# Maxima split on GpSimd, expert weights loaded by SyncE, and two quads weighed together

### What is the reference?

```python
Q = (hs @ q_w + q_b).reshape(B, S, H, HD).transpose(0, 2, 1, 3)     # H = 16 heads
K = (hs @ k_w + k_b).reshape(B, S, H, KPH).transpose(0, 2, 1, 3)    # KPH = 8, S = 2048
V = (hs @ v_w + v_b).reshape(B, S, H, KPH).transpose(0, 2, 1, 3)
scores = jnp.einsum('bhsk,bhtk->bhst', Q[..., :KPH], K) / math.sqrt(KPH)
attn = jax.nn.softmax(scores, axis=-1)
ao = jnp.einsum('bhst,bhtv->bhsv', attn, V)
...
h1 = jnp.einsum('bsd,edf->ebsf', mla_out, w1) + b1[:, None, None, :]   # E = 8 experts
h2 = jnp.einsum('ebsf,efd->ebsd', h1, w2) + b2[:, None, None, :]
```

### What does the change do?

The three-way split of a head's maxima moves from VectorE to GpSimd, which does it ahead of the split of an expert's weights; VectorE then takes three maxima of the next head, before two, until it copies the turned rows. The weights' loads move from GpSimd's queue to SyncE's, into two buffers by turns. The stacked queries shrink from 16 slots to 4. The probability tiles grow from 8 to 10, and TensorE weighs two quads one behind the other every second quad.

```diff
-        qs = sb("qs", [P, H, ST], BF16)
+        qs = sb("qs", [P, KEY_SETS, ST], BF16)
...
-        w_in = sb("w_in", [P, FOUR, 512])
-        pt = sb("pt", [P, 2 * PARTIALS, ST])
+        w_in = sb("w_in", [P, 2, FOUR, 512])
+        pt = sb("pt", [P, PT, ST])
...
+            def load_weights(e):
+                if e >= 2:
+                    sp.wait_ge(w_split, (e - 1) * 2 * FOUR)
+                elif e == 1:
+                    sp.wait_ge(v_set, 2)
+                sp.dma_start(w_in[:, e % 2, 0:2, :], a["L0_ffn_w1"][e].rearrange("(c p) n -> p c n", p=P)).then_inc(w_ld[e % 2], 16)
+                sp.dma_start(w_in[:, e % 2, 2:4, :].rearrange("p i (j d) -> p (i j) d", d=D),
+                             a["L0_ffn_w2"][e].rearrange("(j p) d -> p j d", p=P)).then_inc(w_ld[e % 2], 16)
...
             for h in range(KEY_SETS):
-                sp.wait_ge(q_clear, 1 if h == 0 else 2)
                 load_stack(h)
+            load_weights(0)
             load_shift(0)
             for h in range(H):
                 if h % TG == TG - 1 and h // TG + 1 < GROUPS:
                     load_shift(h // TG + 1)
                 if h < EARLY_HEADS:
                     store_output(h)
                 if h + KEY_SETS < H:
                     load_stack(h + KEY_SETS)
+                if h < E - 1:
+                    load_weights(h + 1)
...
+            def split_weights(e):
+                pool.wait_ge(w_ld[e % 2], 32 * (e // 2 + 1))
...
+            def split_tops(g):
+                pool.wait_ge(tops_max, g + 1)
+                if g:
+                    pool.wait_ge(tops_turned, g)
+                pool.tensor_copy(top_parts[:, 0, :], top[:, g % 2, :]).then_inc(tops_split, 1)
...
+                pool.tensor_tensor(top_parts[:, 2, :], rest[:, :], top_parts[:, 1, :], ALU.subtract).then_inc(tops_ready, 1)
+            for g in range(GROUPS):
+                split_tops(g)
+                if g == 0:
+                    experts_constants(pool, a, ec)
+                elif g <= E:
+                    split_weights(g - 1)
...
-                for u in range(2 if g else 0, TG * UNITS):
+                for u in range(AFTER if g else 0, TG * UNITS):
                     maxima(first + u)
-                split_tops(g)
+                larger_tops(g)
                 if g < GROUPS - 1:
-                    for u in range(2):
+                    for u in range(AFTER):
                         maxima(first + TG * UNITS + u)
                 take_rows(g)
...
-                if r >= 2 * PARTIALS:
-                    s.wait_ge(av_quad, r // PARTIALS - 1)
-                s.activation(pt[:, r % (2 * PARTIALS), :], score_bank(r), ACT.Exp, scale=KPH ** -0.5).then_inc(exp_done, 1)
-                if r % KEY_TILES == PARTIALS - 1 and r >= KEY_TILES:
+                if r >= PT:
+                    s.wait_ge(av_quad, (r - PT) // PARTIALS + 1)
+                s.activation(pt[:, r % PT, :], score_bank(r), ACT.Exp, scale=KPH ** -0.5).then_inc(exp_done, 1)
+                if r % KEY_TILES == PARTIALS + 1 and r >= KEY_TILES:
                     take_output(r // KEY_TILES - 1)
...
-                if 0 < g <= GROUPS and at == 3:
+                if 0 < g <= GROUPS and at == 2 * AFTER - 1:
                     turn_tops(g - 1)
...
-                if k == 1:
+                if k == 2:
                     pe.wait_ge(av_clear, 1)
                     pe.wait_ge(v_set, 2)
-                if k:
+                if k and k % 2 == 0:
+                    weigh(k - 2)
                     weigh(k - 1)
...
+            weigh(H * QUADS - 2)
             sum_last(0)
             weigh(H * QUADS - 1)
```

More of the change, by code:

```diff
@@ L1026 @@
 KEY_SETS = 4
+AFTER = 3
+PT = 10
 FOUR = 4
@@ L1097, in softmax_attention_stage @@
         identb = sb("identb", [P, P], BF16)
-        w_in = sb("w_in", [P, FOUR, 512])
-        v_in = w_in[:, :, :].rearrange("p i (c n) -> p (i c) n", n=LAT)
-        pt = sb("pt", [P, 2 * PARTIALS, ST])
-        tops = sb("tops", [P, TG * NT, 2])
-        top = sb("top", [P, TG * NT])
+        w_in = sb("w_in", [P, 2, FOUR, 512])
+        v_in = w_in[:, 1, :, :].rearrange("p i (c n) -> p (i c) n", n=LAT)
+        pt = sb("pt", [P, PT, ST])
+        tops = sb("tops", [P, 2, NT, 2])
+        top, rest = sb("top", [P, 2, NT]), sb("rest", [P, NT])
         top_parts = sb("top_parts", [P, PARTS, TG * NT], BF16)
@@ L1107, in softmax_attention_stage @@
         den = ks[:, 0:2, :].bitcast(F32).rearrange("p i (c s) -> p (i c) s", s=ST)[0:EARLY, :, :]
-        num = w_in[0:EARLY, :, :]
+        num = w_in[0:EARLY, 0, :, :]
         pick = sb("pick", [P, VW])
@@ L1130, in softmax_attention_stage @@
         av_stored = [sem(f"av_stored{i}") for i in range(2)]
-        w_ld = sem("b_w_ld")
+        w_ld = [sem(f"b_w_ld{i}") for i in range(2)]
+        tops_max, tops_split = sem("tops_max"), sem("tops_split")
         w_split = sem("w_split")
@@ L1147, in load_stack @@
             def load_stack(h):
-                sp.dma_start(qs[0:STACK, h, :], scratch["q"][h * KPH:(h + 1) * KPH, :, :].rearrange("d j s -> (d j) s")
-                             .rearrange("(o r) s -> o r s", o=1).broadcast_to([PARTS, PARTS * KPH, ST])).then_inc(stack_ld[h], 16)
                 if h >= KEY_SETS:
                     sp.wait_ge(shifted_full, (h - KEY_SETS + 1) * KEY_TILES)
-                else:
+                sp.dma_start(qs[0:STACK, h % KEY_SETS, :], scratch["q"][h * KPH:(h + 1) * KPH, :, :].rearrange("d j s -> (d j) s")
+                             .rearrange("(o r) s -> o r s", o=1).broadcast_to([PARTS, PARTS * KPH, ST])).then_inc(stack_ld[h], 16)
+                if h < KEY_SETS:
                     sp.wait_ge(k_minus, h + 1)
@@ L1162, in load_shift @@
                 sp.wait_ge(rows_ready, g + 1)
-                sp.dma_start(qs[STACK:STACK + PARTS, g * TG:(g + 1) * TG, :].rearrange("r u (q s) -> r (u q) s", s=P),
+                sp.dma_start(qs[STACK:STACK + PARTS, g % KEY_SETS, :].rearrange("r (q s) -> r q s", s=P),
                              top_rows[:, g % 2, :]).then_inc(shift_ld[g % 2], 16)
@@ L1170, in store_output @@
                     sp.dma_start(scratch["av"][h, :, q, :], av_out[q * VM:q * VM + VW, h % 2, :]).then_inc(av_stored[h % 2], 16)
+            def load_weights(e):
[6 more added lines that the diff above has]
+                             a["L0_ffn_w2"][e].rearrange("(j p) d -> p j d", p=P)).then_inc(w_ld[e % 2], 16)
+            sp.wait_ge(q_clear, 1)
             for h in range(KEY_SETS):
-                sp.wait_ge(q_clear, 1 if h == 0 else 2)
                 load_stack(h)
+            load_weights(0)
             load_shift(0)
@@ L1209, in _ @@
                              v_in.rearrange("p c (h d) -> p (c h) d", d=KPH)).then_inc(v_set, 1)
[L1211 to L1220, removed]
+            def split_weights(e):
+                pool.wait_ge(w_ld[e % 2], 32 * (e // 2 + 1))
                 for u in range(FOUR):
                     w = w1[:, e, u, :, :] if u < 2 else w2[:, e, u - 2, :, :]
-                    pool.tensor_copy(w[:, 0, :], w_in[:, u, :]).then_inc(w_split, 1)
+                    pool.tensor_copy(w[:, 0, :], w_in[:, e % 2, u, :]).then_inc(w_split, 1)
                     pool.wait_ge(w_split, (e * FOUR + u) * 2 + 1)
-                    pool.tensor_tensor(w[:, 1, :], w_in[:, u, :], w[:, 0, :], ALU.subtract).then_inc(w_split, 1)
+                    pool.tensor_tensor(w[:, 1, :], w_in[:, e % 2, u, :], w[:, 0, :], ALU.subtract).then_inc(w_split, 1)
+            def split_tops(g):
[3 more added lines that the diff above has]
+                pool.tensor_copy(top_parts[:, 0, :], top[:, g % 2, :]).then_inc(tops_split, 1)
+                pool.wait_ge(tops_split, 3 * g + 1)
+                pool.tensor_tensor(rest[:, :], top[:, g % 2, :], top_parts[:, 0, :], ALU.subtract).then_inc(tops_split, 1)
+                pool.wait_ge(tops_split, 3 * g + 2)
+                pool.tensor_copy(top_parts[:, 1, :], rest[:, :]).then_inc(tops_split, 1)
+                pool.wait_ge(tops_split, 3 * g + 3)
+                pool.tensor_tensor(top_parts[:, 2, :], rest[:, :], top_parts[:, 1, :], ALU.subtract).then_inc(tops_ready, 1)
[5 more added lines that the diff above has]
+                    split_weights(g - 1)
             pool.wait_ge(num_ld, 16)
@@ L1235, in _ @@
         def _(v):
-            for heads in (slice(0, 1), slice(1, H)):
-                v.memset(qs[64:ROWS, heads, :].bitcast(F32), 0.0).then_inc(q_clear, 1)
+            v.memset(qs[64:ROWS, :, :].bitcast(F32), 0.0).then_inc(q_clear, 1)
             v.memset(AV[:, :], 0.0).then_inc(av_clear, 1)
@@ L1244, in maxima, with larger_tops @@
                 v.wait_ge(raw_full, u + 1)
-                v.tensor_reduce(tops[:, tile % (TG * NT), half:half + 1], S1[half][:, :], axis=AX.X, op=ALU.max)\
+                v.tensor_reduce(tops[:, tile // NT % 2, tile % NT, half:half + 1], S1[half][:, :], axis=AX.X, op=ALU.max)\
                  .then_inc(raw_taken, 1)
```

(11 more changed lines are left out.)

### Where does the old version spend its time?

The page is one execution under the profiler, slowest core; times in us unless marked ns, Lnnn a source line. Parts: engine busy times, 40 slices in busy tenths (PEclk is TensorE's granted clock), DMA queues, the critical chain, the costliest instruction groups (busy, mean ns, idle before and its releaser), DMA issues. The chain is left out here.

```text
span 895.1 us, 13450 instructions; the slowest of 8 cores (881.5 to 895.1 us)
## 1 busy us (share of the span) xinstructions
PE 805.5 (90%) x5316; PEld 567.8 (63%) x5316; DVE 541.8 (61%) x1040; ACT 357.6 (40%) x604; POOL 151.6 (17%) x177
## 2 busy tenths in 40 slices
PE   0899999999999999999998946887987999899896
PEld 0688878888888889898897931221221222278796
DVE  3743565554565454645435559878877888365456
ACT  1542153512275222634222220666665777632121
POOL 2541020000010000100001016356473000100001
PEclk9999999999999999999999975899989999979998
DMA  7420000000020000100000015532423010300000
GB/s 200 102 72 1 1 31 18 1 1 1 13 66 1 1 1 1 36 19 1 1 1 1 30 47 120 69 115 70 132 68 87 25 40 22 85 1 1 1 1 24
DMA packets 20507, 33.79 MB, mean 38 GB/s; under 512 B 7884, under 2 KB 13668, under 8 KB 20092
## 3 DMA queue, kind: packets, MB, share of 16 engines
q0 software_dynamic: 4672, 16.44, 6.8%
q1 hardware_dynamic: 14108, 16.42, 6.7%
q10 hardware_dynamic: 1664, 0.07, 0.2%
HBM read 28.30 MB, written 4.57 MB: 37 GB/s over the span
## 5 line engine op out<-in xcount | busy, mean ns | idle before, releaser
L1245 DVE TENSOR_REDUCE tops<-raw 128x1 f32<-128x1024 f32 x128 | 150.8, 1218 | 32.6 <-PE raw L1350 32.5
L1332 ACT ACTIVATE pt<-shifted 128x512 f32<-128x512 f32 x244 | 134.9, 598 | 85.2 <-PE shifted L1378 84.5
L1350 PE MATMUL raw<-ks,qs 96*128 96x512 bf16 x256 | 95.6, 423 | 13.9 <-DMA ks<-k_parts 11.2
L1378 PE MATMUL shifted<-qs,ks 96*128 96x512 bf16 x244 | 97.1, 403 | 5.1 <-DMA qs<-top_rows 4.1
L1378 PEld LDWEIGHTS shifted<-qs,ks 96*128 96x128 bf16 x244 | 23.8, 100 | 105.4 <-ACT pt L1332 72.0
L841 PE MATMUL num_den<-vt,work 128*128 128x65 f32 x512 | 71.1, 262 | 0.0
L1389 PE MATMUL av<-pt,v_all 128*9 128x512 f32 x512 | 70.4, 622 | 0.1
L841 PEld LDWEIGHTS num_den<-vt,work 128*128 128x128 f32 x512 | 67.3, 192 | 0.0
L731 PE MATMUL upd<-wo,work 128*128 128x256 f32 x256 | 58.0, 379 | 0.8 <-ACT work L655 0.8
L838 PE MATMUL num_den<-state,qT 128*128 128x130 f32 x256 | 55.4, 298 | 1.0 <-ACT work L674 1.0
L392 DVE TENSOR_TENSOR work<-kq,causal 128x512 f32<-128x512 f32 x64 | 41.1, 684 | 20.9 <-PE kq L802 20.9
(11 more groups left out here) (221 smaller groups left out, 1432.6 us busy)
## 6 DMA issues: line engine op xcount, KB each, us to landing
w_in<-in_L_ffn_w POOLq DMA_DIRECT2D x16, 512.0 KB, 5.0
ks<-k_parts SPq DMA_DIRECT2D x16, 288.0 KB
x<-in_x POOLq DMA_DIRECT2D x4, 512.0 KB, 4.5
x<-in_L_attn_Wf POOLq DMA_DIRECT2D x4, 512.0 KB, 4.3
x_norm<-in_x POOLq DMA_DIRECT2D x3, 512.0 KB, 5.2
k_parts<-parts SPq DMA_DIRECT2D x12, 128.0 KB, 2.3
qs<-q_parts SPq DMA_DIRECT2D x16, 72.0 KB
kT<-in_L_attn_Wk SPq DMA_DIRECT2D x1, 1024.0 KB, 10.1
```

What stands on the lines that cost most here:

```text
L1245: v.tensor_reduce(tops[:, tile % (TG * NT), half:half + 1], S1[half][:, :], axis=AX.X, op=ALU.max)\
L1332: s.activation(pt[:, r % (2 * PARTIALS), :], score_bank(r), ACT.Exp, scale=KPH ** -0.5).then_inc(exp_done, 1)
L1350: last = pe.matmul(S1[unit % 2][:, part * 512:(part + 1) * 512], qs[0:ROWS, h, tile * P:(tile + 1) * P], ks[0:ROWS, h % KEY_SETS, quarter ...
L1378: pe.matmul(score_bank(r), ks[0:ROWS, h % KEY_SETS, c * P:(c + 1) * P], qs[0:ROWS, h, :], start=True, stop=True).then_inc(shifted_full, 1)
```

### What were the times without the change?

| what | before |
|---|---|
| median of 3 runs | 901.74 us |
| the runs | 899.15 to 933.98 us |
| span of the profiled execution, its slowest core (core 7) | 895.1 us |
| spans of the 8 cores | 881.5 to 895.1 us |
| busy: PE / DVE / ACT / POOL | 805.5 / 541.8 / 357.6 / 151.6 us |
| `raw` matmuls, L1350 | 256, 95.6 us busy |
| `shifted` matmuls, L1378 | 244 recorded, 97.1 us busy |
| weighting matmuls, L1389 | 512, 70.4 us busy |
| TensorE waiting for the turned maxima, 500 to 720 us | 17.4 us in 10 waits |

### What did the forecast say?

Seven heads were bound by a loop through rows landing behind the weights, near 15.5 us each. Terms: -1 us there, first head gaining 3.7 less 2, pairing +4.7; about +2, so 903 us, range 888 to 920.

### Faster or slower?

The kernel now needs 4.1% more time.

| what | before | after |
|---|---|---|
| median | 898.78 us (6 runs) | 937.64 us (6 runs) |
| ratio to before, 95% interval | | 1.0411 (1.0386 to 1.0436) |
| span of the profiled execution (after: its own time 936.01 us) | 895.1 us | 934.3 us |
| heads while experts are loaded, mean (core 7; core 3) | 15.60 us | 19.50 us |
| heads with no weights in flight | 11.87 us | 12.85 us |

A forecast was written before the change was run, and what follows sets the result against it.

The forecast's parts named there:

- The wait for VectorE's six small steps: In eight heads with weights splitting, TensorE's 3.7 us wait a head should vanish: 30 us, if nothing replaces it.
- Rows issued behind the megabyte: On SyncE's queue, maxima rows follow the weight loads and land some 10.5 to 12 us after the output was taken.
- The next output is taken six score tiles later: After the rows land, TensorE needs 4.4 us to the next output, giving 15 to 16.5 us a head.
- the seven heads of "near 15.5 us": Seven heads with weights loading were to stay near 15.5 us each, changing the total by -1 us.
- The prediction's rival: Rows behind weights plus halved clock after each wait: seven heads 18 us, +17 with the rest, 923 us; no separate chance.
- GpSimd's order is a second loop: GpSimd, in order, makes the maxima wait for the previous expert: a loop over two heads, estimated at 29.7 us.
- a gain of 3.7 less 2: First head: gains 3.7 us, less 2 for the constants now waited for ahead of its maxima.
- Pairing costs 0.3 us a head and 2 us at the end: Paired weighting makes ScalarE wait, two tiles free: +0.3 us on nine heads and 2 at the end, +4.7.
- Why the rows are late: In the heads with weights, the maxima's rows were taken as issued behind the megabyte of weights, landing 10.5 to 12 us after output.

### Why was the prediction wrong?

The forecast was no change, 903 us, with a range to 920; measured were 937.64 us and a ratio of 1.0411. The main cause is the order of the transfers: SyncE issues a megabyte of expert weights right ahead of the 3 KB rows of maxima that TensorE needs next, the rows arrive with the weights, and TensorE stands idle until then. With the weights issued behind the rows, and nothing else changed, the ratio fell to 0.9954, some 41 us. The pairing makes each of these waits dearer: with each quad weighed by itself, and the weights left ahead of the rows, the ratio fell to 1.0057, some 32 us. Both act in one loop, so the two gains overlap and do not add.

- *The wait for VectorE's six small steps would go, worth 30 us if nothing took its place.* Right in kind. With weights behind the rows and each quad weighed by itself, heads take 11.86 us while experts load, and the fastest run was 875.97 us against 896.08 before, 20 of the 30 us. The small steps were slow beside GpSimd: the one left on VectorE takes 1.16 us there and 0.16 without. The Trainium skill, "SBUF — State Buffer", section "Who interferes with whom", says that a VectorE instruction with two SBUF inputs contends with a GpSimd one that reads SBUF; the trace agrees.
- *Rows issued behind the megabyte land 10.5 to 12 us after the output of a head was taken.* Right at its upper end: 12.0 us on average over the seven heads in which this happens, 11.2 to 12.7. The rows that the prediction read gave 11.9 by themselves (two weight issues ending at 643.3, landing 6.4 us later, output at 637.84); no row gave the 10.5.
- *The next output is taken six score tiles later, 4.4 us at the steady rate.* This is the step that failed, and with it the seven heads of "near 15.5 us". It took 7.7 us on average. Two things were left out of the 4.4. The two quads weighed together stand between the fourth and the fifth tile, ahead of the output; with no weights in flight and at the full clock the same stretch takes 5.4 us for that. And after the wait for the rows, 5.3 us in the head read, TensorE's granted clock was 0.50, 1.2 GHz, for 5 us, so that the two quads alone took 2.7 us for 1.9; this is the other 2.3 us. With each quad weighed by itself, and the output taken after the fourth tile, the stretch took 5.5 us at half the clock and 3.0 at the full one. Seven heads took 19.5 us each: +27.6 us where -1 was forecast. The prediction's rival, rows landing behind the weights and a halved clock after each wait, had this mechanism at 18 us a head and was still too small; its terms, 17 us for the seven heads, 4.7 for the pairs and -1.7 for the first head, on 901.74 before, add up to 921.7 us and not to its 923.
- *GpSimd's order is a second loop, 14.85 us a head.* It did not bind: TensorE waited for GpSimd's split once, 4.2 us, behind the experts' constants. That head grew by 6.0 us, where a gain of 3.7 less 2 was forecast.
- *Pairing costs 0.3 us a head and 2 us at the end, because ten tiles leave ScalarE two free.* Much too small. A head with no weights in flight went from 11.87 to 12.85 us, and back to 11.86 with single quads; the end, from the last head's maxima to the last output, went from 16.9 us to between 20.4 and 22.0 on four cores read. With the weights behind the rows, the fastest run was 892.86 us with pairs and 875.97 without: 17 us for pairing by itself, where 4.7 were forecast. The reason given is there, but it is not the only limit: ScalarE waits 1.8 us in a pair for the weighing, not 1.5; an eleventh tile halved this wait, ScalarE then waited as long for score tiles, and the head stayed at 12.82. TensorE makes no score tile while it weighs for 1.9 us, and VectorE too runs dry for 1.5 us. Whether the two score banks or the two buffers of the first pass hold the pair then was not tried.
- *Why the rows are late* was in the prediction only as standing behind the weights. Sent from ScalarE's queue, the rows did not help the time (ratio 1.0438); with half of the weights' bytes their way shortened from 6.75 us on average to 4.8, and the time to 919.41 us. So it is the bytes in flight, not the place in one queue. The Trainium skill, "DMA: Bandwidth & Descriptors", section "Queues, rings and completion order", says that the increment of a semaphore lands only after every earlier write of that transfer engine, across its queues; the rows' arrival with the weights agrees. The same section of the Trainium skill says that a transfer engine takes the queues it has work for by turns, packet by packet, by which a small transfer on a queue of its own should slip past; from ScalarE's queue it came at most 1.9 us ahead of the weights. Whether the rows or only their signal came late, no run here shows.

### What carries over to other kernels?

When bulk loads move to the engine that also issues small urgent transfers, look at what is issued right behind them: on both queues tried, the small one paid for the bytes already in flight. Issue the bulk right behind the urgent transfer, where it has a whole period to land. And work that is put together into longer bursts on one engine can lose more than it saves: ask what its neighbours do during a burst. Here two quads in one go saved TensorE 0.1 us, and the pair took 0.5 us longer.

### What did the runs show of the hardware?

3 KB sent from ScalarE's queue 0.7 us after the second of two 896 KB loads on SyncE's took 10.0 us from issue to use, and with two 512 KB loads in flight 5.7 us on average. Without weights in flight the same rows took 3.5 us from SyncE's queue (748.27 to 751.78 in the trace after). Two quads weighed in one go take 1.84 us at the full clock, two taken singly about 0.97 each.
